# Adding the second layer's bias on GpSimd to the kept rows, one frame ahead

**Profile.** One profiled execution on the slowest core, in us unless ns is written; L12 is line 12 of the kernel. 1 busy time (PEld: TensorE's weight loads), 2 busy tenths in 40 slices (PEclk: granted clock), 3 DMA queues, 4 the chain that ended last, 5 costly groups with the idle time before them and its releaser, 6 DMA issues.

```text
span 1508.5 us, 35322 instructions
## 1 busy us (share of the span) xinstructions
PE 1429.6 (95%) x10966; PEld 995.6 (66%) x10966; DVE 1188.4 (79%) x4046; ACT 1088.7 (72%) x3183; POOL 484.1 (32%) x352
## 2 busy tenths in 40 slices
PE   5999999999999988998699999999999999999997
PEld 4777777777777754444566666666666666666663
DVE  6888888888888867832278888888888888888876
ACT  4788888888888853424777777777777777777761
POOL 2122222222222210234344535344353443534410
PEclk8999999999999999999699999999999999999999
DMA  3222222222222129658222222222222222222100
GB/s 119 69 84 72 76 83 83 76 83 83 76 71 86 54 80 325 190 147 258 86 71 85 63 84 84 71 84 69 84 75 79 78 76 84 69 78 84 50 15 21
DMA packets 108424, 136.05 MB, mean 90 GB/s; under 512 B 17202, under 2 KB 78546, under 8 KB 108116
## 3 DMA queue, kind: packets, MB, share of 16 engines
q1 hardware_dynamic: 85684, 109.27, 22.9%
q10 hardware_dynamic: 21984, 24.52, 5.3%
q0 software_dynamic: 704, 1.60, 0.3%
HBM read 91.68 MB, written 43.68 MB: 90 GB/s over the span
## 4 chain that ended last, share of the span: by engine, by line
PE 78%; DVE 13%; issue 4%; ACT 3%; POOL 1%; DMA 1%; DVEq 0%; ACTq 0%; POOLq 0%
PE big L1160 16%; PE work L914 12%; PE big L927 9%; PE big L914 8%; PE turn L982 7%; PE big L971 6%; PE work L995 4%; PE big L939 4%; DVE x L1680 3%; PE big L908 2%; PE turn L1176 2%; DVE acc L1654 2%; DVE z L1309 1%; DVE x L1676 1%; PE big L1005 1%
## 5 line engine op out<-in xcount | busy, mean ns | idle before, releaser
L1654 DVE SCALAR_TENSOR_TENSOR acc<-big,coef_low,acc 128x256 f32<-128x256 f32 x448 | 216.5, 483 | 48.0 <-PE big L1160 33.2
L726 ACT ACTIVATE probs<-masked,negmax 128x256 f32<-128x256 f32 x512 | 254.2, 508 | 0.0
L541 POOL TENSOR_TENSOR rstd<-var,minus_half 128x2 f32<-128x2 f32 x96 | 68.0, 708 | 405.2 <-DVE var L1305 405.2
L1378 DVE CUSTOM_DVE_ANT_0 masked<-big,mask_nm 128x256 f32<-128x256 f32 x512 | 185.9, 420 | 15.1 <-PE big L971 7.4
L667 POOL TENSOR_TENSOR wide_masked<-wide,mask_ds 128x1024 f32<-128x1024 f32 x64 | 184.5, 2903 | 22.5 <-POOL mask_ds L607 8.8
L1160 PE MATMUL big<-ew_hi,z_hi 128*128 128x512 f16 x512 | 152.9, 380 | 0.4 <-DVE acc L1654 0.3
L1160 PE MATMUL big<-ew_lo,z_hi 128*128 128x512 f16 x512 | 152.7, 380 | 0.0
L1160 PE MATMUL big<-ew_hi,z_lo 128*128 128x512 f16 x512 | 152.7, 380 | 0.0
L654 POOL TENSOR_TENSOR masked<-wide,mask_ds 128x512 f32<-128x512 f32 x32 | 40.7, 1273 | 344.2 <-ACT wide L874 344.2
L982 PE MATMUL turn<-ident,probs 128*128 128x128 f32 x1024 | 136.3, 276 | 1.7 <-ACT probsT L687 1.1
L809 ACT ACTIVATE probs<-probs,negmax 128x256 f32<-128x256 f32 x256 | 125.9, 493 | 1.1 <-ACT xl L701 1.0
(11 more groups left out here) (278 smaller groups left out, 3324.8 us busy)
## 6 DMA issues: line engine op xcount, KB each, us to landing
xl_dram<-xl ACTq DMA_DIRECT2D x24, 520.0 KB, 4.5
xl<-xl_dram SPq DMA_DIRECT2D x24, 520.0 KB, 3.6
wide<-asrc_dram SPq DMA_DIRECT2D x24, 512.0 KB, 4.0
x_in<-in_x_dram SPq DMA_DIRECT2D x32, 256.0 KB, 2.8
adj_in<-in_adj_dram SPq DMA_DIRECT2D x32, 256.0 KB, 3.0
x_keep<-in_x_dram SPq DMA_DIRECT2D x32, 256.0 KB, 2.9
x_dram<-x SPq DMA_DIRECT2D x32, 256.0 KB, 2.2
zt_dram<-z2T SPq DMA_DIRECT2D x32, 256.0 KB, 2.0
```

Of the source, the lines that this page charges most:

```text
L726: ins = nc.scalar.activation(probs[u % 2][:, k, :], masked[u % 2][:, k, :], ACT.Exp, bias=negmax[g][:, u, k:k + 1], scale=-1.0, accum_out= ...
L1378: ins = nc.vector.tensor_tensor_reduce(masked[u % 2][:, k, :], big4(0 if u == 0 else 1)[:, k, :], mask_nm[g][:, k % 2, :], -SPLIT ** -2, - ...
L1654: ins = nc.vector.scalar_tensor_tensor(out=acc[cg][:, t, :], in0=bank[t][:, b * D:b * D + D], scalar=coef_low[cg][:, t, 2 * two + b:2 * tw ...
```

**Timings so far.**

- median of 3 runs: 1512.45 us (1509.78 to 1512.55)
- the profiled execution: 1510.32 us, span 1508.5 us
- TensorE matmul busy: 1429.6 us, 95% of the span
- VectorE busy: 1188.4 us, 79%
- ScalarE busy: 1088.7 us, 72%
- GpSimd busy: 484.1 us, 32%
- from 920 to 1440 us (second loop), TensorE: 506.35 of 520 us
- the same, VectorE: 435.20 us
- the same, GpSimd: 226.91 us

**Computes.**

```python
x = x + _L0_gnn_ref(_layernorm(x), adj, ...)
x = x + _L0_ffn_ref(_layernorm(x), ...)
# _L1_gnn_ref: two attention layers; the second has one head of 256 columns
h = elu(gat_layer(_layernorm(x), mask, W1, a_src1, a_dst1, b1, concat=True))
x = x + gat_layer(h, mask, W2, a_src2, a_dst2, b2, concat=False)
#   gat_layer's last step: out = softmax(e) @ xl, and returned is out + bias
x = x + _L1_ffn_ref(_layernorm(x), expert_weights, expert_biases, mixer_w, mixer_b)
```

**Patch.** GpSimd adds `b2_b` to both tiles of `x_keep` in the graph's own frame, behind the inverse root of the graph before and ahead of the masked sum for the second layer. VectorE, one frame later, multiplies the values by the inverse sums and adds these rows in one operation per tile; its addition of `x_keep` over both tiles is gone. GpSimd waits once, ahead of its second loop, for the weights.

```diff
+        keep_shifted = event("keep_shifted", 2)
...
                 if has(-1):
                     inverse_root1(p, q, var_ready2, rstd_ready2)
                 if has(0):
+                    pool.wait_ge(xk_loaded2[g].sem, xk_loaded2[g].now(i))
+                    apart(pool)
+                    nc.gpsimd.tensor_tensor(x_keep[g][:, :, :], x_keep[g][:, :, :],
+                                            b2_b[:, :].unsqueeze(1).broadcast_to([P, NT, D]), ALU.add)\
+                        .then_inc(keep_shifted.sem, 1)
                     pool.wait_ge(wide2_kept.sem, wide2_kept.now(i, g + 1))
...
+            pool.wait_ge(weights2_ready, 2)
             frames(frame2, pool)
...
-                    v.wait_ge(xk_loaded2[q].sem, xk_loaded2[q].now(p))
+                    v.wait_ge(keep_shifted.sem, keep_shifted.now(p, q + 1))
                     for t in range(NT):
                         ins = nc.vector.scalar_tensor_tensor(out=x2[q][:, t, :], in0=work2(0)[:, t, :],
-                                                             scalar=rinv[q][:, 8 + t:9 + t], in1=b2_b[:, :],
+                                                             scalar=rinv[q][:, 8 + t:9 + t], in1=x_keep[q][:, t, :],
                                                              op0=ALU.mult, op1=ALU.add)
-                    link(ins)
-                    nc.vector.tensor_tensor(x2[q][:, :, :], x2[q][:, :, :], x_keep[q][:, :, :], ALU.add)\
-                        .then_inc(x2_ready.sem, 1)
+                    ins.then_inc(x2_ready.sem, 1)
                     v.wait_ge(x2_ready.sem, x2_ready.now(p, q + 1))
```

**After the run.** Run time went down by 1.7%.

The change took the kernel from 1512.26 us (median of 4 runs) to 1485.74 us (4 runs, 1484.66 to 1486.08). The ratio is 0.9833, with a 95% interval of 0.9818 to 0.9848. The profiled execution has a span of 1484.3 us against 1508.5 before, 24.2 us less; its granted clock is 0.983 against 0.982, so TensorE's clock has no part in this. The first turn of z in the second loop starts at 752.77 us before and at 752.78 after: all 24 us come after it, in the second loop.

What follows compares the result with a forecast made beforehand. TensorE's own work was to bound the second loop's frame once its wait for z went: 0.7 us for each of 32 frames, 22 us, plus about 1 us of drain, giving 1490 us, range 1483 to 1503.

Steps and rivals of the forecast that it cites:

- What bounds the frame: Second loop, ahead of turning z: TensorE's idle 0.64 us a frame goes, then TensorE's own work bounds the frame.
- The addition as a wait: VectorE's 128x512 addition of kept rows, 1.54 and 1.71 us in two frames, is partly a wait for GpSimd's masked sums.
- The new operation: VectorE's new row operation, one input in PSUM like the present one, should keep its cost.
- The rest of the gain as slack: z comes 1.5 us earlier or more, against TensorE's 0.64 us wait; the gain beyond that wait becomes slack.
- The first: Rival: GpSimd's addition holds up z or the row maxima, 1.3 us of z lost, 0.3 us gain a frame, near 1503.
- The second rival: z and row maxima both blocked, 2 us against 1.6 removed, 0.4 us in each of 32 frames: 1525 us; slower 0.03.
- The size: Second loop: 0.7 us for each of 32 frames, 22 us, plus about 1 us for the drain behind the last frame.
- GpSimd's time: GpSimd's added 512-element addition, 1.3 us after the reciprocal root, hides in 10.71 us idle before its masked addition.

**Why the prediction was right, and where a step of it missed.**

The main cause of the measured outcome is that VectorE's addition of the kept rows was mostly a wait for GpSimd, in the one chain per frame on which TensorE waited. Before, this 128x512 addition took a median of 1.54 us; with one of its inputs moved to PSUM and nothing else changed it took 0.69 us, and the kernel took 1487.11 us (1483.27 to 1490.21), against 1485.74 with the change (1484.66 to 1486.08) and 1511.78 to 1512.26 before. In their traces the second loop, from the first turn of z to the last, took 708.0 and 708.2 us, against 732.3 before.

- **What bounds the frame.** The prediction said that TensorE's wait ahead of turning z would go and that TensorE's own work would then bound the frame. Right: its wait for z, 13.4 us over 21 frames, is gone, and it is busy for 520.00 of 520 us.
- **The addition as a wait.** The prediction read this, as "partly" so, from one coincidence, the addition ending 0.54 us after GpSimd's masked sums. Right: over the loop it ended 0.54 to 0.56 us after them in each of 29 frames. In the other three, the first, where they had ended 0.95 us before it began, and the last two, where GpSimd makes none, it took 0.69 us even in the kernel before. The Trainium skill, "SBUF — State Buffer", section "Who interferes with whom", says that a VectorE instruction with two SBUF inputs contends with a GpSimd instruction that reads SBUF; the same page's "Summary: rules for kernel authors" says that the second one to issue then blocks fully until the first finishes. The traces agree: 1.54 us with both inputs in SBUF, 0.69 with one in PSUM, under the same GpSimd operation.
- **The new operation.** It was to keep the cost of the old row operation, with one input in PSUM. Right: a median of 479 ns both before and after.
- **The rest of the gain as slack.** This is the step that missed. The prediction had z come 1.5 us earlier or more, with all beyond TensorE's wait left as slack. GpSimd's new addition, placed right behind its inverse root, began 0.09 us before z and held it up: the pair of z operations took 1.66 us instead of 0.72, 0.94 us longer. So z came only some 0.8 us earlier, just TensorE's wait, and next to nothing was left as slack: 0.15 us lay between the end of z and its turn, where 0.13 lay even when TensorE stood waiting. With GpSimd's addition left out (and with it the bias) 0.98 us lay between them, and the kernel took 1484.63 us.
- **The rivals.** The first named just this hold-up of z, and priced the outcome at 1503 us. Its mechanism came true and its price was wrong. It took the whole 1.3 us of GpSimd's addition as lost, where 0.94 were, and counted 1.6 us as removed. In two frames of before, 2.47 and 2.66 us lay between the start of the new rows and their first statistics, and 0.91 us after: 1.56 and 1.75 us removed. Less 0.94, z comes 0.6 to 0.8 us earlier, and the new rows also start some 0.1 us sooner behind the values (0.21 us before, 0.10 after). That just covers TensorE's wait of about 0.8 us, so the whole gain was realised. The second rival had the row maxima behind z held up too, for 1525 us. They were not: the first began 0.40 us after GpSimd's addition had ended (1164.47 against 1164.07) and took 0.41 us.
- **The size.** The prediction took 0.7 us for each of 32 frames, 22 us, and 1 us for what follows the last frame. A frame became 0.81 us shorter (23.69 to 22.88), over 29 frames some 23.4 us, and the first frame gained nothing (its turn starts at 752.77 and 752.78 us). At the end, TensorE's last wait for z fell from 2.11 to 1.37 us, 0.74 us. Together 24.1 of the span's 24.2 us. The medians differ by 26.5 us, since the profiled execution of before, at 1510.32, was one of the faster ones. The predicted 1490 us was so 4 us too high, within its range.
- **GpSimd's time.** That its addition would hide in GpSimd's idle time was right for GpSimd itself: it still idles 10.40 us ahead of the masked sum that follows. It was the wrong place to look for the cost, which falls on VectorE. With GpSimd's addition kept and VectorE's old addition put back, the kernel took 1538.95 us, 27 us more than before, though GpSimd had the time.
- **Where the addition stands.** Moved behind z, it held up one of VectorE's row maxima instead (1.50 us for one that takes 0.42) and the kernel took 1488.96 us, with an interval of its ratio that overlaps the change's.

What was not tried is a place for the addition where VectorE has no such operation under way; with TensorE without gaps, and with the kernel without the addition at all only 1.1 us faster, none of these runs gives a reason to expect a gain of more than about 1 us from it.

**What to carry to other kernels.**

When an operation on VectorE takes much longer than others of its shape, look at what GpSimd does at that moment and whether both end together: the duration may be a wait, and moving one input to PSUM may remove it without removing the operation. Before giving GpSimd work because it is idle, look at which VectorE operations will overlap it, and whether they lie in a chain with room for the whole hold-up. A gain may be just large enough to hide a cost that came with it: here z was ready almost exactly when TensorE wanted it, and the same added operation cost 27 us in the kernel that kept VectorE's old addition.

**What the runs showed of the hardware.**

GpSimd's 128x512 addition held up z, which has one tensor in SBUF as input and two values per partition, from 0.72 to 1.66 us for two tiles of 128x256. The section of the Trainium skill named above also says that VectorE's operation of a tensor with scalars can use the shared ports in a two-port mode and then contends with GpSimd. The hold-up agrees with that; the duration of z without it, 406 ns a tile, does not by itself show which mode it ran in. The row maxima, a custom operation with two SBUF inputs, were held up as well, from 0.42 to 1.50 us. Operations with an input in PSUM were not: the new rows took 472 to 485 ns, and the 128x512 addition 691 to 693 ns, under GpSimd's masked sums too. And the hold-up is nearly whole: the held addition of 0.69 us ended 0.54 to 0.56 us after GpSimd's operation, the held row maximum of 0.42 us ended 0.29 us after it. So by these records (those of GpSimd are rough) either had all but 0.13 to 0.15 us of its own time still ahead of it when GpSimd's ended.

Which of the two waits went by the order in which they began. With GpSimd's addition placed behind z, 13 of 31 frames looked like this (start us, us, operation):

```profile
1144.18 0.42 DVE L1646 CUSTOM_DVE_ANT_0 probs<-wide_masked,relu 128x256 f32<-128x256 f32 x1
1144.20 1.53 POOL L656 TENSOR_TENSOR x_keep<-x_keep,b_b 128x512 f32<-128x512 f32 x1 [1.07 <-DVE z L1318]
...
1144.53 1.49 DVE L1646 CUSTOM_DVE_ANT_0 probs<-wide_masked,relu 128x256 f32<-128x256 f32 x1
```

Here a row maximum began 0.02 us ahead of the addition and took its usual 0.42 us, while the addition took 1.53 us instead of 1.27; the next row maximum, behind the addition, took 1.49.
